# The half swap ahead of the cosine product, both copies of the turned probabilities on ScalarE, table products two heads behind their rows

## The chip, the core and the metric

The kernel runs on one core of a Trainium2 chip, as one launch. The metric is the time of that launch on the device in microseconds. Five engines run their own queues beside each other and wait for one another by semaphores: TensorE (PE; its weight loads PEld), VectorE (DVE), ScalarE (ACT), GpSimd (POOL) and SyncE (SP), which here only issues DMA transfers.

## What is computed

Two layers of the form x + s * silu(g) with a token mixer s and a mixture of experts g, on 4 sequences of 512 tokens with 256 features. The change lies in the stage that computes the second layer's attention, and beside it the tables of the second layer's experts. Cut to that:

```python
h = x * rsqrt(mean(x * x) + EPS) * norm_w
Q, K, V = lora_proj(h, ...)                # 16 heads of 128
Q = Q * cos + rotate_half(Q) * sin         # and K the same
scores = Q @ K.T / sqrt(DH)                # each query sees its last 64 keys
out = softmax(scores + mask) @ V
out = lora_proj(out, wo, ...)
# experts: softmax over 16, the best 4 of each token, sum of the chosen experts' outputs
```

## The kernel before

The profile numbers five stages; the attention one (its stage 4) runs from about 388 to 1068 us of the span. It is a hand-written software pipeline over 64 heads (`NH` = 4 sequences of 16), written out in full for each engine, and each engine works its queue strictly in the written order. In iteration `h` TensorE runs `project(h+2)` (Q into PSUM bank 0, K into bank 1, six matrix products each, line 983), `scores(h+1)` (line 1016), `turn_probs(h)` (transposes into banks 5 and 6, lines 1027 and 1029), `values` for a coming group of four heads (line 998), `attend(h)` (line 1042), and after each fourth head `output` (line 1057).

Between these stand the other engines:

- VectorE: `cosine(h+2, 0)` and `cosine(h+2, 1)` (line 1786, PSUM times the cosine table), `masked(h+1)` (line 1806, scale, mask and row minimum), its half of `probs_out(h)` (line 1819, bank 6), `turned(h+2)` (line 1792, cosine part plus sine part), `inverse(h+1)` (line 1814), then whatever token work is due, and the low half of the attended rows (line 1978), which the output product needs.
- ScalarE: `swap(h+2)` (lines 1375 and 1376: the two halves of the 128 partitions are exchanged, for Q and for K, four copies in all), its half of `probs_out(h)` (line 1381, bank 5), `exponentials(h+1)` (line 1399, four of them), `value_out` (line 1385) and `output_high` (line 1392).
- GpSimd: `sine(h+2)` (line 2157, twice), `normalized(h+1)` (line 2162).

`swap` waits for `cos_rd`, so VectorE's cosine product goes first; `project` of the next head waits for `swap_rd` to overwrite the banks. `attend(h)` waits for both halves of `probs_out(h)`.

Work of other tiles is laid into fixed heads. `SUM_AT` says in which head a tile's eight expert rows are summed (`summed`, then `finish` one head later on VectorE, `half_gate` on ScalarE, line 1331); after the last of four tiles `spreads`, `roots` and `scales` follow. `FOLLOW_AT` says when the tile is turned (line 953 on TensorE); ScalarE does `normed2` (lines 1342 and 1344) a head before and `turned_rows` (lines 1351 and 1352) a head after, and the router product (line 960) stands ahead of the scores. From `T0` = head 35 on, `tables` builds the expert tables on VectorE, and in heads 45 to 52 it makes one `chunk` a head: one-hot rows `ohhi1` (line 1853), their product with the column numbers `ohcol` (line 1856) and `ohlo1` (line 1857). ScalarE then multiplies `ohhi1` by the token number into `ohtok` (line 1451), and in the next head (`CHUNK0` = 46) TensorE multiplies `ohlo1` with `ohtok` and with `ohcol`, eight times each (lines 1010 and 1012), ahead of the scores; `masked` adds the result to `idxf` (line 1803).

Of the kernel before, what the change touches and what calls it, by code (L numbers as in the profile page):

```python
# [8 lines left out]
F16 = mybir.dt.float16  # L9
# [77 lines left out]
def build(nc, io, dbg):  # L87
    ctx = ExitStack()
    with ctx:
# [125 lines left out]
        class Landed:  # L215
# [62 lines left out]
        chosen, counted, counted_rd, exp5_in, exp5_done, chunk_in, tables_done = (  # L278
            sem(n) for n in ("chosen", "counted", "counted_rd", "exp5_in", "exp5_done", "chunk_in", "tables_done"))
# [17 lines left out]
        pt_rd = [loop_sem("pt_rd0", "act", 1, AHEAD), loop_sem("pt_rd1", "dve", 1, AHEAD)]  # L297
# [173 lines left out]
        colA = R6.take(P, NT * K1)  # L471
# [8 lines left out]
        ohtok = R6.take(P, 2, CHUNK, XT, dt=F16)  # L480
# [85 lines left out]
        CHUNK0 = T0 + 11  # L566
# [50 lines left out]
        def _(sp):  # L617
# [103 lines left out]
            for h in range(NH):  # L721
# [7 lines left out]
                if h == T0 + 20:  # L729
# [45 lines left out]
        def _(pe):  # L775
# [195 lines left out]
            def project(h):  # L971
# [7 lines left out]
                for s in range(2):  # L979
                    upto(pe, swap_rd, 2 * h + s - 2)  # L980
# [21 lines left out]
            def scores(h, u):  # L1002
# [3 lines left out]
                if 0 <= h - 1 - CHUNK0 < NCHUNK:  # L1006
                    c = h - 1 - CHUNK0
                    seen(pe, chunk_in, c)
                    for i in range(CHUNK):
                        pe.matmul(ps[4][:, 2 * KW:2 * KW + XT], ohlo1[:, c % 2, i], ohtok[:, c % 2, i], start=(i == 0), stop=False,  # L1010
                                  skip_group_check=True)
                        pe.matmul(ps[4][:, 2 * KW:2 * KW + XT], ohlo1[:, c % 2, i], ohcol[:, c % 2, i], start=False, stop=(i == CHUNK - 1),
                                  skip_group_check=True)
# [6 lines left out]
            def turn_probs(h):  # L1020
                upto(pe, pn_done, h)
                for half in range(2):
                    upto(pe, pt_rd[half], h - 1)
# [8 lines left out]
            def attend(h):  # L1032
# [4 lines left out]
                upto(pe, pt_rd[0], h)  # L1037
                for k in range(TPB):
                    if k == 1:
                        upto(pe, pt_rd[1], h)  # L1040
# [173 lines left out]
        def _(act):  # L1214
# [155 lines left out]
            def swap(h):  # L1370
                for s in range(2):
                    k = 2 * h + s
                    upto(act, cos_rd, k)
# [4 lines left out]
            def probs_out(h):  # L1378
                upto(act, pt_ps, 2 * h)
                upto(act, ot_ps, h - 1)  # L1380
                nc.scalar.activation(pT[:, 0, WIN:2 * KW], ps[5][:, WIN:2 * KW], ACT.Copy).then_inc(pt_rd[0], 1)  # L1381
# [34 lines left out]
            for h in range(NH):  # L1416
# [31 lines left out]
                if 0 <= h - T0 - 10 < NCHUNK:  # L1448
                    c = h - T0 - 10
                    act.wait_ge(picked, c + 1)  # L1450
                    nc.scalar.activation(flat(ohtok[:, c % 2]), flat(ohhi1), ACT.Copy, scale=pid[:, 0:1]).then_inc(chunk_in, 1)
# [69 lines left out]
        def _(dve):  # L1521
# [261 lines left out]
            def cosine(h, s):  # L1783
                upto(dve, proj_mm, 2 * h + s)
                upto(dve, rope_done, 2 * h + s - 2)
                nc.vector.tensor_tensor(qk_c[:, s], ps[s][:, :], cos, ALU.mult).then_inc(cos_rd, 1)  # L1786

            def turned(h, u, s):
                upto(dve, sin_done, 2 * h + s)
                upto(dve, sc_ps, h - 2)  # L1790
# [435 lines left out]
```

## Time and profile before

| | |
|---|---|
| time, median of 3 runs | 1406.01 us (1400.62 to 1410.79) |
| the profiled execution | 1407.52 us, span 1405.7 us, granted clock 0.926 |
| TensorE busy | 1182.0 us (84%), 6401 products |
| VectorE busy | 903.6 us (64%) |
| ScalarE busy | 651.5 us (46%) |
| GpSimd busy | 604.2 us (43%) |
| chain that ended last | PE 48%, DVE 14%, issue 9%, DMA 6%, ACT 6% |

The shares are means over all stages; the change touches only the attention stage, so what counts is which wait ends last there, head by head. A row of the timeline gives the start and the duration in us, the engine, the source line, the operation, what it writes and reads, how many instructions are merged (x12), and in brackets the engine's idle time before it with what released it.

### The profile page before, as it was taken

Reading aid. Unit: us, or ns where it says so; the run is one execution under the profiler, and the core shown is the slowest. Engines: PE = TensorE matmul, PEld = TensorE weight load, DVE = VectorE, ACT = ScalarE, POOL = GpSimd, SP = SyncE. Lnnn points to the kernel's source line nnn. Section 1 sums busy time; section 2 is a strip of 40 time slices with the busy share of each in tenths; the row PEclk is TensorE's granted clock in tenths of the full one; section 3 lists DMA queues with packets and bytes.
Section 4 is the critical chain, followed back from the end, with each engine's and each line's share of the span. In section 5 each row is a group of like instructions: output and inputs, shape, how many; then the busy total and the mean of one; then the engine's idle time right before and its main releaser. Section 6 shows DMA issues by size and latency. Waiting matters only on the chain.

```text
span 1405.7 us, 21792 instructions
## 1 busy us (share of the span) xinstructions
PE 1182.0 (84%) x6401; PEld 750.4 (53%) x6401; DVE 903.6 (64%) x2111; ACT 651.5 (46%) x1679; POOL 604.2 (43%) x549
## 2 busy tenths in 40 slices
PE   5927169792588899989989999889999899999998
PEld 3515144340355667566656566656765566666454
DVE  4875903586487767877876678777554444444476
ACT  2413023352465576666567555555654344444211
POOL 0368945461043334433334334343441377777200
PEclk9968689896699999999999999999998899999999
DMA  8167019997412021211201000002006433333261
GB/s 277 41 247 298 5 25 253 323 308 258 140 61 91 31 67 55 90 61 45 81 30 58 31 31 31 1 31 106 17 1 213 108 98 96 98 97 94 66 195 59
DMA packets 89930, 148.15 MB, mean 105 GB/s; under 512 B 11034, under 2 KB 61853, under 8 KB 87008
## 3 DMA queue, kind: packets, MB, share of 16 engines
q1 hardware_dynamic: 79072, 118.50, 25.7%
q0 software_dynamic: 10752, 28.33, 6.6%
q8 instruction: 55, 0.90, 0.3%
q14 instruction: 51, 0.42, 0.1%
HBM read 103.74 MB, written 45.15 MB: 106 GB/s over the span
## 4 chain that ended last, share of the span: by engine, by line
PE 48%; DVE 14%; issue 9%; DMA 6%; ACT 6%; POOLq 5%; POOL 4%; DVEq 4%; ACTq 2%; SPq 2%; PEld 0%
PE ps L983 7%; PE ps L1057 6%; PE ps L1164 5%; PE ps L1016 4%; POOLq L2112 3%; PE ps L1176 3%; PE ps L1106 2%; PE ps L1174 2%; ACT arena L1399 2%; PE ps L998 2%; DMA arena<-in_wdn 2%; PE ps L1042 2%; PE ps L1124 2%; DVEq L1809 2%; DMA arena<-in_w2T 2%
## 5 line engine op out<-in xcount | busy, mean ns | idle before, releaser
L2157 POOL TENSOR_TENSOR arena<-arena 128x512 f32<-128x512 f32 x128 | 161.0, 1268 | 350.9 <-ACT arena L1376 350.2
L983 PE MATMUL ps<-arena 128*128 128x512 f16 x768 | 180.5, 386 | 0.0
L2162 POOL TENSOR_TENSOR arena<-arena 128x768 f32<-128x768 f32 x64 | 104.8, 1638 | 110.1 <-DVE arena L1814 110.1
L1375 ACT ACTIVATE arena<-ps 64x512 f32<-64x512 f32 x128 | 75.9, 593 | 141.7 <-DVE arena L1786 138.0
L1399 ACT ACTIVATE arena<-arena 128x192 f32<-128x192 f32 x256 | 113.1, 444 | 13.4 <-DVEq L1809 12.3
L983 PEld LDWEIGHTS ps<-arena 128*128 128x128 f16 x768 | 76.3, 99 | 79.8 <-issue 5.5
L1792 DVE TENSOR_TENSOR arena<-arena 128x512 f32<-128x512 f32 x128 | 108.0, 883 | 5.9 <-POOL arena L2157 5.4
L1042 PE MATMUL ps<-arena 128*128 128x192 f32 (+1 forms) x512 | 93.6, 327 | 20.7 <-ACT arena L1381 20.3
L1786 DVE TENSOR_TENSOR arena<-ps,arena 128x512 f32<-128x512 f32 x128 | 85.4, 685 | 36.8 <-PE ps L983 36.0
L2177 POOL DMA_INDIRECT wvo<-xn_d,idx x80 | 77.8, 973 | 70.4 <-PE ps L1158 40.4
L1042 PEld LDWEIGHTS ps<-arena 128*128 128x128 f32 x512 | 88.3, 197 | 36.9 <-issue 29.4
L1057 PE MATMUL ps<-wvo,arena 128*128 128x256 f16 x768 | 94.4, 283 | 12.4 <-ACT arena L1385 6.8
L1016 PE MATMUL ps<-arena 128*128 128x192 f32 x512 | 97.2, 334 | 1.9 <-DVEq L1809 1.7
L998 PE MATMUL ps<-wvo,arena 128*128 128x512 f16 x384 | 95.2, 385 | 2.7 <-ACT arena L1385 2.7
L2181 POOL DMA_INDIRECT z_d<-wvo,put x80 | 80.9, 1011 | 31.5 <-issue 21.0
L1057 PEld LDWEIGHTS ps<-wvo,arena 128*128 128x128 f16 x768 | 75.6, 101 | 29.8 <-issue 9.6
L1016 PEld LDWEIGHTS ps<-arena 128*128 128x128 f32 x512 | 86.4, 193 | 8.6 <-DVEq L1809 2.2
L1164 PE MATMUL ps<-arena,wvo 128*128 x480 | 86.3, 317 | 0.4 <-issue 0.4
L2018 DVE SCALAR_TENSOR_TENSOR wvo<-ps,wvo 128x256 f16<-128x256 f32 x80 | 33.9, 424 | 80.2 <-ACT wvo L1478 80.2
L1806 DVE CUSTOM_DVE_ANT_0 arena<-ps,arena 128x192 f32<-128x192 f32 x256 | 75.8, 351 | 12.4 <-PE ps L1016 12.4
L1376 ACT ACTIVATE arena<-ps 64x512 f32<-64x512 f32 x128 | 75.3, 589 | 1.5
L1027 PE MATMUL ps<-ident,arena 128*128 128x128 f32 x256 | 68.1, 307 | 3.7 <-POOL arena L2162 3.5
(285 smaller groups left out, 2379.0 us busy)
## 6 DMA issues: line engine op xcount, KB each, us to landing
z_d<-wvo SPq DMA_DIRECT2D x4, 4096.0 KB, 28.6
arena<-z_d SPq DMA_DIRECT2D x16, 1024.0 KB, 5.8
arena<-wqk_d SPq DMA_DIRECT2D x16, 1024.0 KB, 5.0
arena<-in_wgu SPq DMA_DIRECT2D x32, 384.0 KB, 9.6
wvo<-z_d SPq DMA_DIRECT2D x16, 512.0 KB, 5.1
arena<-in_wdn SPq DMA_DIRECT2D x32, 192.0 KB, 13.3
arena<-in_w13T SPq DMA_DIRECT2D x4, 1408.0 KB, 13.1
wqk_d<-arena SPq DMA_DIRECT2D x4, 1024.0 KB, 4.1
```

Of the source, the lines that this page charges most:

```text
L983: last = pe.matmul(ps[s][:, :], wqk[gg][:, s * DC + c, w, hh * DH:(hh + 1) * DH], hx[bb][:, :, x, c * P:(c + 1) * P], start=(c == 0 and w ...
L998: last = pe.matmul(ps[2][:, :], hx[bb][:, q, x, c * P:(c + 1) * P], wvo16[:, UNITS + c * NG + g, w], start=(c == 0 and w == x), stop=(c == ...
L1016: last = pe.matmul(ps[3 + q // 2][:, (q % 2) * KW:(q % 2 + 1) * KW], qr[:, u, q * P:(q + 1) * P], kr[:, u, q * P:q * P + KW], start=True, ...
L1042: last = pe.matmul(ps[7][:, k * P:k * P + n], vv[gg][:, k, hh * DH:(hh + 1) * DH], flat(pT)[:, WIN + k * KW:WIN + k * KW + n], start=(k == ...
L1057: last = pe.matmul(ps[2 if half == 0 else 7][:, q * D:(q + 1) * D], oT[gg][:, x, hh, (2 * half + q) * P:(2 * half + q + 1) * P], wvo16[:, ...
L1164: last = pe.matmul(ps[bank][:, 0:2 * F1], lhs[:, x, c * P:(c + 1) * P], w13[:, bass.ds(e, 1), w, c * 2 * F1:(c + 1) * 2 * F1].rearrange("p ...
L1399: nc.scalar.activation(pp[u][:, q, P - WIN:2 * P], sm[:, q], ACT.Exp, bias=mn[:, q:q + 1], scale=-1.0, accum_out=rs[:, q:q + 1])
L1786: nc.vector.tensor_tensor(qk_c[:, s], ps[s][:, :], cos, ALU.mult).then_inc(cos_rd, 1)
L1792: nc.vector.tensor_tensor(dst, qk_c[:, s], qk_s[:, s], ALU.add).then_inc(rope_done, 1)
L2157: nc.gpsimd.tensor_tensor(qk_s[:, s], qk_s[:, s], sin, ALU.mult).then_inc(sin_done, 1)
L2162: nc.gpsimd.tensor_tensor(a, a, ri.unsqueeze(2).to_broadcast([P, TPB, KW]), ALU.mult).then_inc(pn_done, 1)
L2181: pool.indirect_dma_start(z1_d, bass.IndirectOffsetOnAxis(ap=put1[:, j:j + 1], axis=0), y1s[:, j % 4], None, bounds_check=NT * K1 * P - 1, ...
```

## The change

1. `swap` no longer waits for the cosine product but for the projection (`proj_mm`), and `cosine` waits for the swap (`swap_rd`). The next projection waits for `cos_rd`. `turned` waits for `cos_rd` too (its own engine's).
2. Both halves of `probs_out` are copied by ScalarE, under one semaphore, ahead of the exponentials; VectorE's copy is gone.
3. The table column carries the token number within its tile as well (`colA` = 128 (column + 1) + partition, for one chunk), so `ohtok`, ScalarE's product and eight of the sixteen table products a chunk are gone. What a later chunk adds to the index is put in afterwards: for chunks 1 to 7 `masked` makes `later` from the signs and adds it.
4. `CHUNK0` moves one head on: the products of a chunk stand two heads behind its rows. The closing table work and the batch loads that wait for it move one head on too (`k == 11 + NCHUNK`, `T0 + 21`).

```diff
-        CHUNK0 = T0 + 11
+        CHUNK0 = T0 + 12
...
                 for s in range(2):
-                    upto(pe, swap_rd, 2 * h + s - 2)
+                    upto(pe, cos_rd, 2 * h + s - 2)
...
-                    seen(pe, chunk_in, c)
+                    seen(pe, picked, c)
                     for i in range(CHUNK):
-                        pe.matmul(ps[4][:, 2 * KW:2 * KW + XT], ohlo1[:, c % 2, i], ohtok[:, c % 2, i], start=(i == 0), stop=False,
-                                  skip_group_check=True)
-                        pe.matmul(ps[4][:, 2 * KW:2 * KW + XT], ohlo1[:, c % 2, i], ohcol[:, c % 2, i], start=False, stop=(i == CHUNK - 1),
+                        pe.matmul(ps[4][:, 2 * KW:2 * KW + XT], ohlo1[:, c % 2, i], ohcol[:, c % 2, i], start=(i == 0), stop=(i == CHUNK - 1),
                                   skip_group_check=True)
...
             def swap(h):
                 for s in range(2):
                     k = 2 * h + s
-                    upto(act, cos_rd, k)
+                    upto(act, proj_mm, k)
                     upto(act, rope_done, k - 2)
...
-                nc.scalar.activation(pT[:, 0, WIN:2 * KW], ps[5][:, WIN:2 * KW], ACT.Copy).then_inc(pt_rd[0], 1)
+                nc.scalar.activation(pT[:, 0, WIN:2 * KW], ps[5][:, WIN:2 * KW], ACT.Copy).then_inc(pt_rd, 1)
+                upto(act, pt_ps, 2 * h + 1)
+                nc.scalar.activation(pT[:, 1, 0:2 * KW], ps[6][:, 0:2 * KW], ACT.Copy).then_inc(pt_rd, 1)
...
-                if 0 <= h - T0 - 10 < NCHUNK:
-                    c = h - T0 - 10
-                    act.wait_ge(picked, c + 1)
-                    nc.scalar.activation(flat(ohtok[:, c % 2]), flat(ohhi1), ACT.Copy, scale=pid[:, 0:1]).then_inc(chunk_in, 1)
...
             def cosine(h, s):
-                upto(dve, proj_mm, 2 * h + s)
-                upto(dve, rope_done, 2 * h + s - 2)
+                upto(dve, swap_rd, 2 * h + s)
...
                 if 0 < h - 1 - CHUNK0 < NCHUNK:
+                    c = h - 1 - CHUNK0
+                    nc.vector.tensor_scalar(later, ps[4][:, 2 * KW:2 * KW + XT], 0.0, float(CHUNK * P * c), ALU.is_gt, ALU.mult)
                     nc.vector.tensor_tensor(idxf, idxf, ps[4][:, 2 * KW:2 * KW + XT], ALU.add)
+                    dve.drain()
+                    nc.vector.tensor_tensor(idxf, idxf, later, ALU.add)
...
-            def probs_out(h):
-                upto(dve, pt_ps, 2 * h + 1)
-                upto(dve, ot_ps, h - 1)
-                nc.vector.tensor_copy(pT[:, 1, 0:2 * KW], ps[6][:, 0:2 * KW]).then_inc(pt_rd[1], 1)
...
-                if k == 10 + NCHUNK:
+                if k == 11 + NCHUNK:
```

The order of ScalarE's queue in one ordinary head, before (`ps0` and `ps1` hold Q and K, `ps5` and `ps6` the turned probabilities):

```order
L1375 ACTIVATE arena<-ps0 64x512 [waits rope_done,cos_rd]
L1376 ACTIVATE arena<-ps0 64x512
L1375 ACTIVATE arena<-ps1 64x512 [waits rope_done,cos_rd]
L1376 ACTIVATE arena<-ps1 64x512
L1381 ACTIVATE arena<-ps5 128x320 [waits ot_ps,pt_ps]
L1399 ACTIVATE arena<-arena 128x192 [waits rs_done,pt_ps,sm_done]
```

and of the change:

```order
L1373 ACTIVATE arena<-ps0 64x512 [waits rope_done,proj_mm]
L1374 ACTIVATE arena<-ps0 64x512
L1373 ACTIVATE arena<-ps1 64x512 [waits rope_done,proj_mm]
L1374 ACTIVATE arena<-ps1 64x512
L1379 ACTIVATE arena<-ps5 128x320 [waits ot_ps,pt_ps]
L1381 ACTIVATE arena<-ps6 128x384 [waits pt_ps]
L1399 ACTIVATE arena<-arena 128x192 [waits rs_done,pt_ps,sm_done]
```

The four half copies now wait for the projection, and a second copy of probabilities stands ahead of the exponentials. VectorE's queue from one head into the next in the table heads, before (`ps4` holds the table products; of the eight rows of the mask step one stands):

```order
L1786 TENSOR_TENSOR arena<-ps0,arena 128x512 [waits rope_done,proj_mm]
L1786 TENSOR_TENSOR arena<-ps1,arena 128x512 [waits rope_done,proj_mm]
L1803 TENSOR_TENSOR arena<-arena,ps4 128x80 [waits pe_done,sc_ps]
L1806 ISA arena<-ps3,arena 128x192
...
L1819 COPY arena<-ps6 128x384 [waits ot_ps,pt_ps]
L1792 TENSOR_TENSOR arena<-arena 128x512 [waits sc_ps,sin_done] x2
L1814 RECIPROCAL arena<-arena 128x4 [waits pn_done,pe_done]
L1853 TENSOR_TENSOR arena<-iota_bf,arena 128x640 [waits chunk_in]
L1856 TENSOR_TENSOR arena<-arena 128x640
L1857 TENSOR_TENSOR arena<-iota_bf,arena 128x1024
```

and of the change:

```order
L1781 TENSOR_TENSOR arena<-ps0,arena 128x512 [waits swap_rd]
L1781 TENSOR_TENSOR arena<-ps1,arena 128x512 [waits swap_rd]
L1800 TENSOR_SCALAR arena<-ps4 128x80 [waits pe_done,sc_ps]
L1801 TENSOR_TENSOR arena<-arena,ps4 128x80
L1803 TENSOR_TENSOR arena<-arena 128x80
L1806 ISA arena<-ps3,arena 128x192
...
L1788 TENSOR_TENSOR arena<-arena 128x512 [waits sc_ps,cos_rd,sin_done] x2
L1814 RECIPROCAL arena<-arena 128x4 [waits pn_done,pe_done]
L1847 TENSOR_TENSOR arena<-iota_bf,arena 128x640
L1850 TENSOR_TENSOR arena<-arena 128x640
L1851 TENSOR_TENSOR arena<-iota_bf,arena 128x1024
```

The copy is gone from VectorE's queue, the cosine products wait for ScalarE, the chunk waits for nobody, and two short steps have come ahead of the mask.

## Rows read from the trace of the kernel before

**Rows 1.** the waits view, TensorE, 388 to 1068 us: total us, times, longest us

```profile
PE ps L1042 <- ACT arena L1381: 20.3, 17, 2.4
...
PE ps L1057 <- ACT arena L1385: 6.8, 10, 1.0
```

**Rows 2.** the groups view, TensorE: count, busy us, mean ns, idle before and releaser

```profile
L1010 PE MATMUL ps<-arena 128*128 128x80 f16 x64 | 5.6, 201 | 11.6 <-ACT arena L1451 11.6
```

**Rows 3.** the timeline of one quiet head: start, duration, engine, line [idle before]

```profile
995.57 2.75 PE L983 MATMUL ps<-arena 128*128 128x512 f16 x12
...
997.06 0.69 DVE L1786 TENSOR_TENSOR arena<-ps,arena 128x512 f32<-128x512 f32 x1 [0.60 <-PE ps L983]
...
997.79 0.59 ACT L1375 ACTIVATE arena<-ps 64x512 f32<-64x512 f32 x1 [7.27 <-DVE arena L1786]
...
999.66 0.36 DVE L1806 CUSTOM_DVE_ANT_0 arena<-ps,arena 128x192 f32<-128x192 f32 x1 [0.61 <-PE ps L1016]
...
1000.30 0.44 ACT L1381 ACTIVATE arena<-ps 128x320 f32<-128x320 f32 x1
...
1000.92 0.46 ACT L1399 ACTIVATE arena<-arena 128x192 f32<-128x192 f32 x1 [0.18 <-DVEq L1809]
...
1001.05 0.56 DVE L1819 COPY arena<-ps 128x384 f32<-128x384 f32 x1 [0.19 <-PE ps L1029]
...
1002.89 0.60 ACT L1385 ACTIVATE arena<-ps 128x512 f32<-128x512 f32 x1
...
1003.40 2.75 PE L983 MATMUL ps<-arena 128*128 128x512 f16 x12
```

**Rows 4.** the timeline, TensorE, start of the output product at 989.9 us

```profile
989.94 1.14 PE L1057 MATMUL ps<-wvo,arena 128*128 128x256 f16 x9
...
991.30 4.43 PE L1057 MATMUL ps<-wvo,arena 128*128 128x256 f16 x39 [0.22 <-DVE arena L1978]
```

**Rows 5.** the timeline of a head in which VectorE comes late

```profile
839.72 0.68 DVE L1978 SCALAR_TENSOR_TENSOR arena<-ps,arena 128x512 f16<-128x512 f32 x1
...
840.32 1.28 DVE L1786 TENSOR_TENSOR arena<-ps,arena 128x512 f32<-128x512 f32 x2
...
841.03 0.59 ACT L1375 ACTIVATE arena<-ps 64x512 f32<-64x512 f32 x1 [4.64 <-DVE arena L1786]
...
843.80 0.45 ACT L1399 ACTIVATE arena<-arena 128x192 f32<-128x192 f32 x1
...
844.05 1.21 PE L1042 MATMUL ps<-arena 128*128 128x192 f32 x6 [2.38 <-ACT arena L1381]
```

**Rows 6.** the timeline between two heads that each turn a tile

```profile
744.08 2.75 PE L983 MATMUL ps<-arena 128*128 128x512 f16 x12
...
752.55 0.60 ACT L1392 ACTIVATE arena<-ps 128x512 f16<-128x512 f32 x1
...
753.07 2.75 PE L983 MATMUL ps<-arena 128*128 128x512 f16 x12
...
754.60 0.38 ACT L1352 ACTIVATE arena<-ps 128x256 f32<-128x256 f32 x1
```

**Rows 7.** the timeline of the table heads: their first projection, then one chunk

```profile
869.48 2.75 PE L983 MATMUL ps<-arena 128*128 128x512 f16 x12
...
909.63 0.24 DVE L1803 TENSOR_TENSOR arena<-arena,ps 128x80 f32<-128x80 f32 x1 [1.26 <-PE ps L1016]
...
913.05 0.79 DVE L1853 TENSOR_TENSOR arena<-iota_bf,arena 128x640 f16<-128x640 bf16 x1
913.92 1.93 DVE L1856 TENSOR_TENSOR arena<-arena 128x640 f16<-128x640 f16 x1
...
915.78 1.21 DVE L1857 TENSOR_TENSOR arena<-iota_bf,arena 128x1024 f16<-128x1024 bf16 x1
```

**Rows 8.** the timeline, GpSimd, one normalising product beside table work

```profile
846.11 2.96 POOL L2162 TENSOR_TENSOR arena<-arena 128x768 f32<-128x768 f32 x1 [1.31 <-DVE arena L1814]
```

More of the change, by code:

```diff
@@ L277, in build @@
         kept = [sem(f"kept{b}") for b in range(NB)]
-        chosen, counted, counted_rd, exp5_in, exp5_done, chunk_in, tables_done = (
-            sem(n) for n in ("chosen", "counted", "counted_rd", "exp5_in", "exp5_done", "chunk_in", "tables_done"))
+        chosen, counted, counted_rd, exp5_in, exp5_done, tables_done = (
+            sem(n) for n in ("chosen", "counted", "counted_rd", "exp5_in", "exp5_done", "tables_done"))
         tabs_in = sem("tabs_in")
@@ L296, in build @@
         pt_ps = loop_sem("pt_ps", "pe", 1, AHEAD)
-        pt_rd = [loop_sem("pt_rd0", "act", 1, AHEAD), loop_sem("pt_rd1", "dve", 1, AHEAD)]
+        pt_rd = loop_sem("pt_rd", "act", 1, AHEAD)
         ot_ps = loop_sem("ot_ps", "pe", 1, AHEAD)
@@ L470, in build @@
         hiA = R6.take(P, NT * K1)
-        colA = R6.take(P, NT * K1)
+        colA = R6.take(P, CHUNK)
+        later = R6.take(P, XT)
         etf = R6.take(1, XT)
@@ L479, in build @@
         ohlo1 = R6.take(P, 2, CHUNK, P, dt=F16)
-        ohtok = R6.take(P, 2, CHUNK, XT, dt=F16)
         ohcol = R6.take(P, 2, CHUNK, XT, dt=F16)
@@ L728, in _ @@
                     load_group(h // GH + 2)
-                if h == T0 + 20:
+                if h == T0 + 21:
                     sp.wait_ge(tables_done, 1)
@@ L1022, in turn_probs @@
                 for half in range(2):
-                    upto(pe, pt_rd[half], h - 1)
+                    upto(pe, pt_rd, 2 * h - 2 + half)
                     for q in range(2):
@@ L1036, in attend @@
                     upto(pe, op_rd, 2 * n - 1)
-                upto(pe, pt_rd[0], h)
+                upto(pe, pt_rd, 2 * h)
                 for k in range(TPB):
                     if k == 1:
-                        upto(pe, pt_rd[1], h)
+                        upto(pe, pt_rd, 2 * h + 1)
                     n = min(KW, SEQ - k * P)
@@ L1789, in turned @@
                 upto(dve, sin_done, 2 * h + s)
+                upto(dve, cos_rd, 2 * h + s)
                 upto(dve, sc_ps, h - 2)
@@ L1851, in chunk @@
                 at = slice(CHUNK * c, CHUNK * (c + 1))
-                seen(dve, chunk_in, c - 1)
                 nc.vector.tensor_tensor(ohhi1, iota_bf[:, 0:XT].unsqueeze(1).to_broadcast([P, CHUNK, XT]),
@@ L1855, in chunk @@
                 dve.drain()
-                nc.vector.tensor_tensor(ohcol[:, c % 2], ohhi1, colA[:, at].unsqueeze(2).to_broadcast([P, CHUNK, XT]), ALU.mult)
+                nc.vector.tensor_tensor(ohcol[:, c % 2], ohhi1, colA.unsqueeze(2).to_broadcast([P, CHUNK, XT]), ALU.mult)
                 nc.vector.tensor_tensor(ohlo1[:, c % 2], iota_bf[:, :].unsqueeze(1).to_broadcast([P, CHUNK, P]),
@@ L1915, in tables @@
                     nc.vector.tensor_scalar(hiI, dstI, 7, None, ALU.arith_shift_right)
-                    nc.vector.tensor_scalar(colA, iota[:, 0:NT * K1], 1.0, float(P), ALU.add, ALU.mult)
+                    nc.vector.tensor_scalar(colA, iota[:, 0:CHUNK], 1.0, float(P), ALU.add, ALU.mult)
                     dve.drain()
+                    nc.vector.tensor_scalar(colA, colA, pid[:, 0:1], None, ALU.add)
                     nc.vector.tensor_copy(loA, loI)
@@ L1959, in _ @@
                     masked(h + 1)
-                probs_out(h)
                 if ahead:
```

## The prediction

> **What bounds the kernel now.** The page first: TensorE is busy 84% of the span, but the change lies in the attention stage, so I read TensorE's waits there. Three matter: `attend` waits 20.3 us for ScalarE's copy of probabilities, `output` 6.8 us for `value_out` [rows 1], the table products 11.6 us for `ohtok` [rows 2]. The change aims at the first and the last and does nothing for the other.
>
> Then the timeline of a quiet head. The next projection starts 7.83 us after this one (995.57 to 1003.40), and TensorE waits for nothing. I call the start of the exponentials E. Here it is 5.35 us behind the projection, and `value_out` starts 1.97 us behind E [rows 3].
>
> In an output head that chain shows. `value_out` ends at 5.35 + 1.97 + 0.60, which is 7.9, as late as TensorE is done with `attend`; the output product starts behind it, about 8.05. It stops after nine pieces and waits 0.22 us for VectorE's low half, which hangs on the same chain [rows 4]. So in a quiet head E has slack; in an output head, and in one that turns a tile (it waits for `value_out` too), each delay of E goes to the end.
>
> Last, a head in which VectorE comes late. Its cosine products start at 840.32, the swap at 841.03, E is 843.80, and `attend` has waited 2.38 us [rows 5]. From the cosine start to E it takes 3.48 us, from the swap to E 2.77.
>
> **The change, part by part.**
>
> *Swap first, in a quiet head.* The swap may start when the cosine product now does (997.06), 0.73 us sooner. Four copies take 4 x 0.61 = 2.44, the second cosine product then 0.6 (two take 1.28 [rows 5]), the mask 1.26 (999.66 to 1000.92 [rows 3]): E is 4.3 behind the swap, at 1001.37. The new copy of 384 columns starts no sooner than VectorE's did, at 1001.05. Its price lies between the 0.44 us of 320 columns and the 0.60 of 512 [rows 3]; I take 0.49, nearest to the first, and E is about 1001.5. Both agree: E comes **0.55 us later in every quiet head**. `attend` doesn't mind, since VectorE's copy of 0.56 us ended as late. Three quiet output heads (15, 39, 59) each pay 0.55.
>
> *Where VectorE is late.* The swaps are done before it arrives. From the cosine start to E are then 1.28 + 1.26, 2.5 in place of 3.48, and `attend` no longer waits. But E, not `attend`, sets the next output, so of the 20.3 us most was slack that `output` hands back as a wait of its own.
>
> *Where ScalarE is late.* E came 2.77 behind the swap, now 4.3: 1.5 lost. That meets the heads that turn tiles. There `output_high`, `normed2` and `turned_rows` run without a gap from 752.55 to 754.98. The new ring is 1.97 + 0.6 + 2.43 + 4.3 = 9.3, and 0.1 for a step of VectorE's between the cosine products, against TensorE's 8.99 (744.08 to 753.07) [rows 6]: +0.4 in each of six such heads. Heads 9, 22 and 31, which come behind the square roots with ScalarE already late, pay up to the 1.5 and what they bring along: +1.2, +1.7 and +2.5.
>
> *The table products.* The eight of line 1010, with the eight of line 1012 in between, fill 5.6 / 8 = 0.7 us a head [rows 2], so eight fewer save 0.35. The wait for `ohtok` goes, and with it the chain from the chunk to the products. What remains is VectorE's own ring. From E: 1.97, 0.15 for the reciprocal, chunk 3.9 (913.05 to 916.99 [rows 7]), low half 0.6 (839.72 to 840.32 [rows 5]), cosines and mask 2.5, new index steps. Those are two more on 128x80 and a drain. They cost nothing if they hide in the wait for scores, up to 0.6 by the 0.24 of their neighbour [rows 7]; I take 0.45, since VectorE is the late one there. Sum 9.6 against 8.2 on TensorE, so about 1.5 of lateness per chunk head. Followed through: E is 5.9 in head 45, VectorE free 6.6 later, which is 4.7 into head 46, E there 7.2 and in output head 47 8.6. Behind that output it starts anew with 6.4 in head 48 and has 7.9, 9.4 and 11.0 by output head 51; the closing work brings 8.3 in head 55. All in place of 5.35.
>
> *Moved by one head.* The closing table work goes from head 53 to 54 (closer to output head 55, counted there). SP's batch loads, which wait for it, go from head 55 to 56; their shared weights are first read in head 61, five quiet heads or 39 us on. I cost that at nothing; without this cover it would be at most one head, 7.8.
>
> *GpSimd.* The sine products now run while VectorE does token or table work. The chunk's product of 640 elements took 1.93 us where the 1024 elements after it took 1.21 [rows 7]: it waited about 1.1 us for the normalising product beside it. The other way round that product took 2.96 us beside table work [rows 8]. So a collision costs whoever comes second. I expect it in small steps with drains between them (head 41, and the closing work in 54), one to two times 1.1, so 1.9 us each, and 0.35 in the index steps of heads 48 and 52. Between the chunk's last two products there is no drain, and I expect the sine to wait there.
>
> The Trainium skill says the same of the mechanism ("SBUF — State Buffer", Who interferes with whom): VectorE with two SBUF inputs and GpSimd share one port pair, and the second to issue blocks until the first has finished. The two rows agree with it. It speaks against this change, which brings GpSimd forward: by that rule the order of issue decides, and the sum is 1409 if VectorE's pair is in first, 1416 if the sine is (rival 1).
>
> **The sum by stretch** (heads start with line 983).
> - Heads 0 to 8: VectorE-late and ScalarE-late heads balance, +0.6.
> - Heads 9 to 35: 5.4 + 6 x 0.4 + 0.55, less 0.6 of `attend` waits: +7.8.
> - Heads 36 to 44: -2.6 (the 2.38 of head 42 and a little), -0.4 (the counts come sooner), +0.4 and +0.55 at the outputs, +1.9 for the port: -0.2.
> - Heads 45 to 55: now 995.57 - 869.48 = 126.1 [rows 3, 7]. Eight ordinary heads at 7.83 and three output heads at 13.68 (8.05 and 995.57 - 989.94 for the product) are 103.7; the lateness adds 3.3 + 5.65 + 2.95, products 1.8, port 2.6. That is 120.0: -6.1.
> - Heads 56 to the end: +0.55, and 0.6 where the last heads' chain runs through both copies: +1.1.
>
> Together +3.2, against the profiled execution's 1407.52: 1410.7. That run lies 1.5 above the median of the runs shown, 1406.01, so I forecast **1409**, 0.2% more. One per cent (14 us) is about what a measurement of this kernel can tell from no change, so this is none.
>
> **The rivals.**
> 1. *GpSimd gets between the chunk's products.* For it: the sine is ready about when the normalising product ends, while VectorE still waits. Against: in [rows 8] VectorE's undrained pair kept GpSimd out. Six chunk heads pay 1.1 each, all of it reaching an output: 1409 + 6.6, or 1416. Chance 0.20.
> 2. *VectorE keeps up in the table heads.* If its product costs 0.83 (1.93 less 1.1), because the normalising product is over or late, the ring is 8.5 and the lateness 0.4 a head: 6.6 less, 1402. With the rings of the turned tiles hidden as well (2.4) 1400. For: VectorE loses the 0.56 us copy everywhere. Against: the normalising product still starts beside the chunk. Chance 0.17.
> 3. *ScalarE becomes the bound.* Its ring in a quiet head is 1.97 + 1.0 (two copies of 512) + 4.3 = 7.3 against 7.83, a slack of about 0.55. If the handovers between ScalarE and VectorE, now two more in a row, cost over that together, every quiet head is longer. At 1.05 some 30 heads pay 0.5: 1424. For: ScalarE gets 0.49 us a head more. Against: the handover from cosine to swap in [rows 3], 997.75 to 997.79, is short. This is the slower side. Chance 0.08.
>
> That the waits of `attend` only move to `output` is part of the forecast, whose chance is 0.55.
>
> **Numbers.** Below 1396 lies little more than what rival 2 leaves out, above 1421 rival 3 and a worse rival 1, together under 0.2: the range is 1396 to 1421. Faster by over 1% (under 1392) needs all of rival 2 and more, 0.07. Slower by over 1% (over 1420) is rival 3 and the end of rival 1, 0.14. Within 1%: 0.79.
>
> **What the profile would show.** Right: the swap starts about 1.5 us behind the projection in quiet heads, E about 5.9, the period stays 7.83; `attend` waits under 6 us in all, `output` more than the 6.8 and the low half's share now; no wait ahead of the table products; heads 45 to 55 take about 120 us, heads 9 to 35 about 8 more than before. Wrong: a quiet head longer than 7.9 (rival 3); the chunk's third product well over its 1.21 us (rival 1); output heads 47 and 51 without a wait for `value_out` (rival 2). If heads 9 to 35 do not lengthen, my 4.3 from swap to E is wrong.

## The result, and the profile after

The changed kernel takes **1425.44 us** (median of 10 runs, 1420.17 to 1429.76) against 1404.83 of the kernel before (10 runs): ratio 1.0144, 95% interval 1.012 to 1.0167. It is slower by 1.4%, where 0.2% was forecast, and lies 4 us above the range. The span of the profiled execution grew from 1405.7 to 1424.9 us. Of these 19.2 us 17.8 lie in heads 0 to 60 of the attention stage (651.2 to 669.0, from the start of head 0 to the start of head 61); the rest lies ahead of them and behind them.

Where it went is read from the attention stage, cut at the same heads as in the prediction. The windows view, kernel before, then the changed kernel, one row each for heads 0 to 8, 9 to 35, 36 to 44, 45 to 55, 56 to 60 (window, its length, busy time of each engine with its instructions, granted clock of TensorE, DMA share, GB/s):

```profile
388.60:490.90 102.30, 87.82 (x467) 58.18 (x465) 81.06 (x188) 56.85 (x144) 40.89 (x29) 0.95 0.18 62
490.90:776.20 285.30, 267.19 (x1542) 185.29 (x1540) 213.89 (x561) 188.88 (x477) 111.50 (x82) 0.99 0.18 60
776.20:869.50 93.30, 84.59 (x470) 56.76 (x468) 70.60 (x185) 51.85 (x137) 36.69 (x27) 0.98 0.07 24
869.50:995.60 126.10, 113.66 (x726) 78.50 (x724) 94.28 (x222) 71.26 (x175) 47.80 (x34) 0.96 0.14 52
995.60:1039.80 44.20, 43.75 (x249) 30.24 (x247) 26.93 (x76) 27.94 (x73) 18.56 (x14) 1.00 0.00 1
```

```profile
391.50:494.30 102.80, 90.74 (x467) 60.33 (x465) 70.04 (x178) 60.51 (x151) 40.27 (x29) 0.90 0.18 62
494.30:793.10 298.80, 272.53 (x1542) 188.37 (x1540) 191.59 (x536) 199.72 (x504) 111.67 (x82) 0.97 0.17 57
793.10:887.50 94.40, 87.16 (x470) 58.63 (x468) 65.02 (x175) 55.52 (x146) 36.39 (x26) 0.95 0.07 23
887.50:1016.00 128.50, 114.22 (x661) 77.41 (x659) 98.18 (x227) 69.24 (x178) 55.76 (x34) 0.93 0.14 50
1016.00:1060.50 44.50, 43.86 (x250) 30.31 (x249) 24.13 (x71) 29.12 (x75) 18.59 (x14) 1.00 0.00 1
```

Against the forecast by stretch (+0.6, +7.8, -0.2, -6.1, about +1 to the end) it was +0.5, +13.5, +1.1, +2.4, +0.3. Two stretches carry the miss: heads 9 to 35, and the table heads 45 to 55, which got longer where they should have got shorter. The granted clock is lower in every stretch but the last, and that was in no term of my sum.

The waits of TensorE in the changed kernel's attention stage (total us, times, longest), against [rows 1]:

```profile
PE ps L1055 <- ACT arena L1385: 25.4, 14, 3.6
PE ps L1040 <- ACT arena L1379: 9.6, 7, 3.9
PE ps L953 <- ACT arena L1385: 7.7, 9, 2.5
PE ps L1025 <- POOL arena L2156: 6.1, 5, 2.1
```

`attend` (L1040) gave up half of its 20.3 us, and `output` (L1055) waits 25.4 us for `value_out` (L1385) where it waited 6.8: handed on, as forecast, though in another amount. A wait ahead of the table products is no longer in the list.

A quiet head (one that turns no tile, has no token or table work and no output product), the timeline from 1016.03 on, against [rows 3]:

```profile
1016.03 2.75 PE L983 MATMUL ps<-arena 128*128 128x512 f16 x12
...
1017.53 0.59 ACT L1373 ACTIVATE arena<-ps 64x512 f32<-64x512 f32 x1 [9.16 <-PE ps L983]
...
1020.05 0.69 DVE L1781 TENSOR_TENSOR arena<-ps,arena 128x512 f32<-128x512 f32 x1 [0.60 <-ACT arena L1374]
...
1021.47 0.49 ACT L1381 ACTIVATE arena<-ps 128x384 f32<-128x384 f32 x1 [0.48 <-PE ps L1027]
...
1021.91 0.46 ACT L1399 ACTIVATE arena<-arena 128x192 f32<-128x192 f32 x1
```

The swap starts 1.50 us behind the projection, the copy of 384 columns takes 0.49, and E is 5.88 (it was 5.35). The next projection starts at 1023.87, the period is still 7.83.

A chunk in the table heads, VectorE's timeline, against [rows 7]:

```profile
930.44 0.79 DVE L1847 TENSOR_TENSOR arena<-iota_bf,arena 128x640 f16<-128x640 bf16 x1
931.31 1.93 DVE L1850 TENSOR_TENSOR arena<-arena 128x640 f16<-128x640 f16 x1
933.16 2.29 DVE L1851 TENSOR_TENSOR arena<-iota_bf,arena 128x1024 f16<-128x1024 bf16 x1
```

The third product takes 2.29 us, not 1.21. GpSimd's sine pair ran beside it, and longer too:

```profile
932.78 3.80 POOL L2151 TENSOR_TENSOR arena<-arena 128x512 f32<-128x512 f32 x2 [0.22 <-ACT arena L1374]
```

And an output product, TensorE's timeline of head 55:

```profile
1003.01 1.46 PE L1040 MATMUL ps<-arena 128*128 128x192 f32 x8 [1.27 <-DVE arena L1972]
1008.02 8.18 PE L1055 MATMUL ps<-wvo,arena 128*128 128x256 f16 x48 [3.55 <-ACT arena L1385]
1016.03 0.38 PE L983 MATMUL ps<-arena 128*128 128x512 f16 x1
```

After a stop of 3.55 us the same 48 pieces take 8.18 us, where [rows 4] show 5.79 with a stop of 0.22 inside. The windows view has the granted clock of this stretch at 0.64, a mixture of the two levels, 1.2 and 2.4 GHz:

```profile
1008.00:1016.00 8.00, 7.98 (x48) 5.99 (x49) 1.38 (x2) 0.37 (x1) 0.96 (x1) 0.64 0.57 208
```

### The profile page after: what moved, and what is told of

Same layout as the page of the kernel before. It is cut to its first block, busy times and chain, and to the rows that moved or that the text cites. A ratio compares the mean times of both kernels' runs of the same rounds, so it can differ in the third digit from the quotient of the medians.

```text
span 1424.9 us, 21486 instructions
## 1 busy us (share of the span) xinstructions
PE 1195.3 (84%) x6337; PEld 756.7 (53%) x6337; DVE 865.2 (61%) x2062; ACT 671.5 (47%) x1735; POOL 611.4 (43%) x549
## 3 DMA queue, kind: packets, MB, share of 16 engines
q1 hardware_dynamic: 79072, 118.50, 25.4%
## 4 chain that ended last, share of the span: by engine, by line
PE 44%; DVE 12%; ACT 9%; issue 8%; DVEq 8%; DMA 5%; POOLq 5%; ACTq 4%; POOL 3%; SPq 2%; PEld 1%; PEldq 0%
PE ps L1055 7%; PE ps L983 6%; PE ps L1162 5%; DVEq L1809 4%; ACT arena L1399 4%; PE ps L1174 3%; POOLq L2106 3%; ACTq L1401 3%; PE ps L1172 2%; DMA arena<-in_wdn 2%; PE ps L1104 2%; ACT arena L1374 2%; PE ps L1122 2%; PE ps L1014 2%; PE ps L998 2%
## 5 line engine op out<-in xcount | busy, mean ns | idle before, releaser
L2151 POOL TENSOR_TENSOR arena<-arena 128x512 f32<-128x512 f32 x128 | 169.0, 1329 | 265.9 <-ACT arena L1374 265.2
L983 PE MATMUL ps<-arena 128*128 128x512 f16 x768 | 183.7, 391 | 0.0
L1055 PE MATMUL ps<-wvo,arena 128*128 128x256 f16 x768 | 101.0, 295 | 29.2 <-ACT arena L1385 25.4
L983 PEld LDWEIGHTS ps<-arena 128*128 128x128 f16 x768 | 77.3, 101 | 82.5 <-issue 10.0
L1040 PE MATMUL ps<-arena 128*128 128x192 f32 (+1 forms) x512 | 95.2, 332 | 13.2 <-ACT arena L1379 10.4
L1040 PEld LDWEIGHTS ps<-arena 128*128 128x128 f32 x512 | 91.4, 202 | 27.2 <-issue 14.4
L1055 PEld LDWEIGHTS ps<-wvo,arena 128*128 128x128 f16 x768 | 79.3, 106 | 49.5 <-issue 27.7
L1788 DVE TENSOR_TENSOR arena<-arena 128x512 f32<-128x512 f32 x128 | 83.9, 697 | 13.9 <-issue 13.9
```

The source lines that it names most:

```text
L983: last = pe.matmul(ps[s][:, :], wqk[gg][:, s * DC + c, w, hh * DH:(hh + 1) * DH], hx[bb][:, :, x, c * P:(c + 1) * P], start=(c == 0 and w ...
L1040: last = pe.matmul(ps[7][:, k * P:k * P + n], vv[gg][:, k, hh * DH:(hh + 1) * DH], flat(pT)[:, WIN + k * KW:WIN + k * KW + n], start=(k == ...
L1055: last = pe.matmul(ps[2 if half == 0 else 7][:, q * D:(q + 1) * D], oT[gg][:, x, hh, (2 * half + q) * P:(2 * half + q + 1) * P], wvo16[:, ...
L1788: nc.vector.tensor_tensor(dst, qk_c[:, s], qk_s[:, s], ALU.add).then_inc(rope_done, 1)
L2151: nc.gpsimd.tensor_tensor(qk_s[:, s], qk_s[:, s], sin, ALU.mult).then_inc(sin_done, 1)
```

## The experiments: one part at a time

The first question was which part costs. Four kernels on one chip. **swap_only** is the kernel before with the swap first:

```diff
-                    upto(pe, swap_rd, 2 * h + s - 2)
+                    upto(pe, cos_rd, 2 * h + s - 2)
...
-                    upto(act, cos_rd, k)
+                    upto(act, proj_mm, k)
...
-                upto(dve, proj_mm, 2 * h + s)
-                upto(dve, rope_done, 2 * h + s - 2)
+                upto(dve, swap_rd, 2 * h + s)
...
```

> The kernel before with the swap ahead of the cosine product and nothing else. Three theories of the 20 us that the change cost. T1, the order of swap and cosine product: wherever ScalarE or VectorE runs late the row of steps from the projection to the exponentials is longer, the output and the turns start later, TensorE stands longer there and its clock falls more often; this kernel then carries the loss, 1418 to 1430 us, with about twice the half-clock time of the kernel before (37.5 us) in the attention stage. T2, the table heads (chunks of products that meet the sine on GpSimd): this kernel has the old tables, so it stays at 1400 to 1410. T3, the second copy on ScalarE: it stays at 1400 to 1410 too.

**copies_only** is the kernel before with both copies on ScalarE:

```diff
+                upto(act, pt_ps, 2 * h + 1)
+                nc.scalar.activation(pT[:, 1, 0:2 * KW], ps[6][:, 0:2 * KW], ACT.Copy).then_inc(pt_rd, 1)
...
-                nc.vector.tensor_copy(pT[:, 1, 0:2 * KW], ps[6][:, 0:2 * KW]).then_inc(pt_rd[1], 1)
```

> The kernel before with both halves of the turned probabilities copied by ScalarE and nothing else. T1 (order of swap and cosine product): 1396 to 1408, since VectorE gives up 0.56 us a head and ScalarE gains about as much ahead of the exponentials. T2 (table heads): the same. T3 (second copy on ScalarE): 1415 or more.

**tables_only** has the change's table products alone:

```diff
-        CHUNK0 = T0 + 11
+        CHUNK0 = T0 + 12
...
-                    seen(pe, chunk_in, c)
+                    seen(pe, picked, c)
...
```

> The kernel before with the new table products alone (one product a column, two heads behind its rows, no copy by ScalarE for it). T1: 1390 to 1400, since the stops of TensorE ahead of the table products (11.6 us, [rows 2]) go. T2 (the table heads lose by the sine between VectorE's products of a chunk): 1405 to 1412, with the chunk's last product at 2.3 us in most chunks. T3: like T1.

**cosine_first** is the changed kernel with swap_only's diff turned round, so that the cosine product goes first again:

> The changed kernel with the cosine product put back ahead of the swap; copies and tables stay as changed. T1: the loss is gone, 1388 to 1402, and the half-clock time of the attention stage is back at 30 to 45 us. T2: 1415 to 1425, the table heads as long as in the changed kernel. T3: 1415 to 1425, the heads 9 to 35 as long as in the changed kernel.

Later came **swap_tables**, the changed kernel with the second copy on VectorE again:

> The changed kernel with the second half of the turned probabilities copied by VectorE again: swap first and new table products stay. The four runs so far: swap alone 1421.8, copies alone 1431.8, tables alone 1404.2, copies and tables 1427.8, all three 1425.4, before 1407.3. Theory A: the copy and the swap are two ways of making the same thing late, the start of the exponentials, and the later of the two sets it, so that their losses overlap; this kernel then still has the swap's loss, 1413 to 1422. Theory B: the copy is the loss and the swap only costs where tables are old: 1400 to 1409.

Measured (medians; ratio to the runs of before on the same chip with its interval; last column: start of head 0 to start of head 61, from the first products of L983 in each profiled execution, which leaves out the earlier stages):

| kernel | us | ratio | heads 0 to 60 |
|---|---|---|---|
| before | 1407.3 (first four), 1405.9 (swap_tables) | | 651.2 |
| changed | 1425.4 | 1.0144 (1.012 to 1.0167) | 669.0 |
| swap_only | 1421.8 | 1.0099 (1.0065 to 1.0134) | 659.6 |
| copies_only | 1431.8 | 1.0169 (1.0139 to 1.0199) | 675.9 |
| tables_only | 1404.2 | 0.9976 (0.9953 to 0.9999) | 645.3 |
| cosine_first | 1427.8 | 1.014 (1.01 to 1.0179) | 670.5 |
| swap_tables | 1417.6 | 1.0074 (1.0049 to 1.0098) | 660.9 |

T1's time holds for swap_only and T3's for copies_only, and each fails on the other's kernel; cosine_first, which T1 put at 1402 or less, came out as slow as the changed kernel. T1's second mark for swap_only, about twice the time at half clock, failed: the granted clock over heads 0 to 60 was 0.97 there, 0.98 in the kernel before, 0.95 in the changed one. For tables_only neither T1's range (1390 to 1400) nor T2's (1405 to 1412) was met. So both parts lose (theory A, in whose range swap_tables lies), and their losses don't add: alone 14.5 and 24.5 us, together with the tables 20.

In heads 0 to 60 swap_only is only 8.4 us over the kernel before; in its profiled execution the first projection of the stage starts 6.6 us later (378.15 against 371.54), ahead of all that the edit touches. The four kernels with the new tables show the overlap best: 645.3 us without swap and copy, 660.9 with the swap (+15.6), 670.5 with the copy (+25.2), 669.0 with both (+23.7), no more than the copy alone. The quiet head shows how they overlap. In copies_only (timeline):

```profile
1020.13 2.75 PE L983 MATMUL ps<-arena 128*128 128x512 f16 x12
...
1025.56 0.49 ACT L1383 ACTIVATE arena<-ps 128x384 f32<-128x384 f32 x1 [0.26 <-PE ps L1029]
1025.95 0.45 ACT L1401 ACTIVATE arena<-arena 128x192 f32<-128x192 f32 x1
```

E is 5.82 here by the second copy ahead of it, 5.88 in swap_only by the later mask, and 5.88 in the changed kernel with both: the later of two delays counts. In a head whose mask comes late, E was 1.10 us behind the mask's end before and is 1.48 in copies_only. And what VectorE was to gain by the copy it doesn't have to make, it loses waiting. The groups view, sum of the two products of the rotation, kernel before and copies_only (heads 0 to 63):

```profile
L1792 DVE TENSOR_TENSOR arena<-arena 128x512 f32<-128x512 f32 x127 | 107.3, 884 | 5.3 <-POOL arena L2157 4.9
```

```profile
L1794 DVE TENSOR_TENSOR arena<-arena 128x512 f32<-128x512 f32 x127 | 120.0, 983 | 30.7 <-POOL arena L2153 24.8 <-issue 5.8
```

It comes sooner, waits 24.8 us for GpSimd's sine instead of 4.9, and then takes 0.98 us instead of 0.88. In cosine_first the same group waits 27.0 us for the sine and takes 1.03. So putting the cosine product back gave nothing: with the copy on ScalarE, either order makes E late (5.82 in the quiet heads of cosine_first).

The tables alone gain 3 us. T2's mark, the chunk's third product at 2.3 us, is absent from tables_only, cosine_first and swap_only (at most 1.22 in all eight) and there in swap_tables (median 2.28): the collision needs the earlier swap and the new tables together. That fits the swap costing 8.4 us with the old tables and 15.6 with the new ones.

## The experiments: the clock, the output and the port

**after_keep** is the changed kernel with small unused products in eight of its long waits ahead of an output product, so that TensorE is busy through them (the diff); **before_keep** is the kernel before with 16 of them in each of six of its own:

```diff
+            STOPS = {0: 40, 1: 40, 4: 40, 6: 24, 7: 32, 11: 52, 12: 50, 13: 52}
                 upto(pe, ot_rd, n * GH + GH - 2)
+                for _ in range(STOPS.get(n, 0)):
+                    pe.matmul(ps[6][:, 2 * KW:2 * KW + P], ones_bf[:, :], ones_bf[:, :], start=True, stop=True, skip_group_check=True)
```

> The changed kernel with small unused products of TensorE (128 columns, 24 to 52 of them, into columns of a bank that nobody reads) in the long waits ahead of the output products of eight of the sixteen output stretches (heads 3, 7, 19, 27, 31, 47, 51, 55, where the changed kernel's TensorE stands 1.7 to 3.6 us). Theory C: most of the loss is the lower clock after these waits (in heads 3 and 7 the output products take 9.5 and 9.7 us in place of 5.55); with TensorE busy through them the time falls to 1405 to 1415 and the half-clock time of heads 0 to 60 from 64.9 us to 40 or less. Theory A alone (the waits themselves are the loss): 1421 to 1429, as the waits are as long as before.

> The kernel before with the same kind of small unused products (16 of them) in the waits ahead of its own longer-standing output products (heads 3, 7, 19, 27, 31, 43). Theory C said that the clock's falls are more in the changed kernel than before: then this gains less than the 11 us that the changed kernel gained, 1400 to 1406, and the difference of the two kernels with the clock held (1414.3 less this) is what the change costs without the clock: 8 to 14 us. If the kernel before loses as much to its clock as the changed one: 1393 to 1397.

after_keep took 1414.25 us (1.0059, 1.0034 to 1.0083), before_keep 1405.52 (0.9995, 0.9961 to 1.0028). Head 55 again, TensorE's timeline of after_keep:

```profile
993.54 1.46 PE L1040 MATMUL ps<-arena 128*128 128x192 f32 x8 [1.26 <-DVE arena L1976]
994.84 3.07 PE L1051 MATMUL ps<-ones_bf 128*128 128x128 bf16 x52
998.47 5.64 PE L1059 MATMUL ps<-wvo,arena 128*128 128x256 f16 x48 [0.56 <-ACT arena L1389]
```

The output starts at the same place in the head (13.29 us behind its projection, 13.37 before) and takes 5.64 instead of 8.18. Little else moved: from the projection to E, heads 44 to 55 agree to 0.02 us. So theory C is shown for these stops: heads 0 to 60 fall from 669.0 to 658.4, 8.1 of it in the eight heads whose stops were filled. In the kernel before the like gives 651.2 to 647.0, of which 2.8 is head 7 (20.45 to 17.61 us), and its median didn't move by more than its uncertainty. Of the 17.8 us that these heads grew by, about 10.6 less 4.2, or 6.4, is then clock; only about, since falls come and go between executions (tables_only ran head 7 in 17.61 us without any such products). The output products say the same: those of heads 31, 47, 51 and 55 are together 6.4 us longer in the changed kernel than in the kernel before. The other 11.4 us (658.4 against 647.0) are what the change costs with these stops filled in both kernels. Behind other stops, which nobody filled, the clock fell too, as behind the 1.91 us of `attend` in head 21 and the 2.05 us ahead of the turned tile in head 23 (granted clock 0.50 right behind each).

The stops themselves come from ScalarE's order: copies, exponentials, `value_out`, `output_high`. **after_outfirst** (from the changed kernel), **before_outfirst** (from the kernel before) and **tables_outfirst** (from tables_only) put `value_out` and `output_high` ahead of the exponentials in every fourth head, and VectorE's reciprocal behind the low half of the attended rows there:

```diff
-                if h + 1 < NH:
+                late = h % GH == GH - 1
+                if h + 1 < NH and not late:
                     exponentials(h + 1, (h + 1) % 2)
...
                 output_high(h)
+                if h + 1 < NH and late:
+                    exponentials(h + 1, (h + 1) % 2)
...
```

> The changed kernel with ScalarE's value copy and output copy put ahead of the exponentials in the heads that are followed by output products (every fourth), and VectorE's reciprocal behind its remainder there. If the waits ahead of the output products (25.4 us behind the value copy in the changed kernel) and the clock that falls behind them carry the loss: 1398 to 1412, and that wait under 8 us. If the late exponentials cost by the turns of the next head instead, those wait more and the time stays at 1420 to 1430.

> The kernel before with the value copy and the output copy ahead of the exponentials in every fourth head, and nothing else: with the new tables it was 1395.2. If the order at the output is worth about as much with the old tables (tables alone gave 3 us): 1396 to 1400. If it only pays together with the new tables: 1403 to 1408.

> The kernel before with the new table products and the same order on ScalarE and VectorE at the output products. Its waits there are 9.2 and 4.5 us with the tables alone; most of them gone, and the clock's falls behind them: 1388 to 1400. If late exponentials make the next head's turns wait: 1404 or more.

after_outfirst 1402.79 us (0.999, 0.9967 to 1.0014), heads 0 to 60 in 648.2; before_outfirst 1401.21 (0.9967, 0.994 to 0.9994), 641.6; tables_outfirst 1395.16 (0.992, 0.9884 to 0.9956), 639.1. before_outfirst lies between its two ranges (1396 to 1400 and 1403 to 1408), the other two in their first. In after_outfirst the wait for `value_out` ahead of the output is gone; the output stops for VectorE's low half instead, later and mostly shorter (the waits view; in the changed kernel 3.4 us in 3):

```profile
PE ps L1055 <- DVE arena L1975: 17.2, 15, 2.8
```

So heads 0 to 60 lost 20.8 us, more than the 17.8 that the change had added, with swap, copies and tables all in place and with E itself later at the outputs (8.53 against 5.88 in head 15): there the later exponentials cost by what stands behind them in ScalarE's queue. This is not all of the change's cost, since the kernel before gains 9.6 us by the same order (651.2 to 641.6): with it in both kernels the change still costs 6.6 us in these heads, and against tables_outfirst swap and copy cost 9.1.

**after_sinelate** holds GpSimd's sine until the chunk is made:

```diff
             for h in range(NH):
+                if 0 < h - T0 - 10 <= NCHUNK:
+                    pool.wait_ge(picked, h - T0 - 10)
                 if h + 2 < NH:
                     sine(h + 2)
```

> The changed kernel with GpSimd's sine products held, in the eight heads behind a chunk, until VectorE has made that chunk. Theory D: in the table heads the sine gets beside the last product of a chunk, which took 2.28 us in five of eight chunks in place of 1.21, and VectorE's ring there grows by 1.07 us a head; held, that product is at 1.21 in all eight, the exponentials start at 8 to 9 us in heads 47, 51, 55 (9.26, 12.22, 10.67 now), and the time falls by 4 to 9 us, to 1416 to 1421. If VectorE then only waits for the later sine, or if the ring is hidden by ScalarE: 1423 to 1428.

1420.37 us (1.0105, 1.0062 to 1.0149; the interval overlaps that of the changed kernel, so the gain rests on the trace), heads 45 to 55 in 123.1 instead of 128.5. The source view of the chunk's third product, changed kernel and after_sinelate (shortest, median and longest of eight):

```profile
L1851 DVE TENSOR_TENSOR arena<-iota_bf,arena x8: 1212/2284/2289, 898.1 to 981.0; 128x1024 f16<-128x1024 bf16 x8
```

```profile
L1851 DVE TENSOR_TENSOR arena<-iota_bf,arena x8: 1209/1212/1219, 901.9 to 981.5; 128x1024 f16<-128x1024 bf16 x8
```

**after_keep_sinelate** has both:

> The changed kernel with both the small products in the output waits and the held sine. In the table heads 45 to 55 (128.6 us) the one alone gave 123.3 and the other alone 123.1. If the port and the clock are two costs that add: 118 to 120 us for these heads, which is what was forecast, and 1405 to 1411 in all. If the clock's falls are only what the longer ring brings: 122 to 124 there, 1410 to 1416.

1409.53 us (1.0021, 1.0002 to 1.0041). Its windows row of heads 45 to 55:

```profile
880.50:999.50 119.00, 114.79 (x816) 82.28 (x815) 93.64 (x227) 69.33 (x178) 48.07 (x34) 1.00 0.16 55
```

119.0 us at full clock, where either alone gave 123: the two very nearly add (5.2 and 5.5 us alone, 9.6 together).

**after_valuefirst** moves `value_out` alone ahead of the exponentials, in the heads that turn a tile and have no output behind them:

```diff
+                first = bool(tiles_at(FOLLOW_AT, h)) and h % GH < GH - 1
+                if first:
+                    value_out(h // GH + 1, h % GH)
                 if h + 1 < NH:
                     exponentials(h + 1, (h + 1) % 2)
...
-                if h + GH < NH:
+                if h + GH < NH and not first:
                     value_out(h // GH + 1, h % GH)
```

> The changed kernel with ScalarE's value copy ahead of the exponentials in the eleven heads (9, 10, 12, 22, 24, 25, 31 left out where output products follow, 32, 33, 34) in which TensorE turns a tile of rows behind it. Theory E: heads 9 to 35 grew by 13.5 us where 7.8 were forecast because the turning of rows waits for the value copy, which is queued behind the later exponentials (waits of 0.43 to 2.47 us ahead of L953); with it first these waits go, heads 9 to 35 are 4 to 8 us shorter, the time 1417 to 1422. If something else made them long (the turned rows' own copies on ScalarE, TensorE's projection that waits for them in heads 10 and 23): within 2 us of the changed kernel's stretch.

1427.6 us (1.0158, 1.013 to 1.0187), heads 9 to 35 in 302.7 where they took 298.8. Head 9 of the changed kernel and heads 9 and 10 of after_valuefirst, TensorE's timeline:

```profile
494.31 2.75 PE L983 MATMUL ps<-arena 128*128 128x512 f16 x12
...
505.43 0.69 PE L953 MATMUL ps<-ident,arena 128*128 128x128 f32 x2 [2.47 <-ACT arena L1385]
...
506.34 1.06 PE L983 MATMUL ps<-arena 128*128 128x512 f16 x2
```

```profile
492.78 2.75 PE L983 MATMUL ps<-arena 128*128 128x512 f16 x12
...
501.28 0.38 PE L953 MATMUL ps<-ident,arena 128*128 128x128 f32 x2
...
501.72 2.75 PE L983 MATMUL ps<-arena 128*128 128x512 f16 x12
...
505.85 0.59 PE L960 MATMUL ps<-gtT,arena 128*128 128x17 f32 x4 [1.38 <-ACTq L1351]
```

Head 9 shrinks from 12.03 to 8.94 us, and head 22 as well (11.13 to 8.97). But where the wait was about 0.4 us nothing is won: head 12 falls from 9.36 to 8.71 and head 13 rises from 8.28 to 8.83. The exponentials now come later, and the next head's router products stop for the turned rows (L1351). One such stop, 3.25 us in head 26, brought a fall of the clock and a head of 16.0 us. Neither expected range was met: as a cure for the stretch theory E failed. That the value copy made heads 9 and 22 long is shown, the rest of the stretch is not.

**best** joins what paid: tables_outfirst, but with the old order in heads 11, 23 and 31, where it lengthened the first two (15.7 against 14.56 us), and `value_out` first in heads 9 and 22 alone.

> The kernel before with the new table products, the value copy and the output copy ahead of the exponentials at the output products where no tile of rows is turned, and the value copy alone ahead in heads 9 and 22. The order at the output cost 1.14 us in heads 11 and 23, which keep the old one here: 1390 to 1396. If the waits that go come back in the next head: 1396 to 1400.

1390.3 us, **0.9895 of the kernel before (0.9869 to 0.992)**, heads 0 to 60 in 635.7. It uses neither the swap first nor the second copy on ScalarE.

## Why the prediction was wrong

**Quiet heads: right.** Swap 1.50, E 5.88, period 7.83, copy 0.49: all as worked out. A quiet output head grew by 0.29 (13.68 to 13.97), not 0.55, as the stop of 0.22 inside the output [rows 4] went.

**Handed to the output: right in kind, wrong in size and price.** `attend` still waits 9.6 us (forecast under 6), `output` 25.4. I priced these stops at their own length alone.

**The first failed step: "Eight ordinary heads at 7.83 and three output heads at 13.68".** That counts every output product at the length it has at full clock. Behind stops of 3.3 to 3.6 us it took 6.9, 6.9 and 8.2 us in heads 47, 51 and 55, and in head 31, behind 2.14 us, 7.1 where it had been 5.6. (Heads 3 and 7, with 9.5 and 9.7 behind 2.56 us, are no part of the miss: they took 9.2 and 10.4 in the kernel before.) With TensorE kept busy in eight stops the time fell by 11 us. The page "TensorE: Matmul & The Clock Gate" of the Trainium skill says of a loop whose products wait for transfers (HAM oscillation) that the wait puts TensorE's clock back to half, so that the work behind it starts cold; head 55 agrees, with a granted clock of 0.64 behind the stop and 1.00 with it filled. A wait that went from `attend` to `output` was thus worth more than its length in its new place.

**The second: "Between the chunk's last two products there is no drain, and I expect the sine to wait there".** It got in in five of eight chunks, 1.07 us each: rival 1. Its price of 6.6 was near, 5.4 measured on the stretch and 5 on the median, though I gave it a chance of 0.20 only. [Rows 8] showed one order of issue, and I took it for the rule. The page "SBUF — State Buffer" of the Trainium skill (Who interferes with whom) says that the second to issue waits; the traces agree, as the sine pair, which started 0.38 us ahead of the chunk's third product, took 3.80 us and VectorE's products beside it 1.93 and 2.29. My ring of 9.6, from one E to the next in the chunk heads, was 10.1 to 10.6, and 9.1 to 9.8 with the sine held. With both causes away the stretch took 119.0 us, 1 less than the 120.0 forecast, which still held 2.6 for the port elsewhere; E in head 55 came at 10.2 instead of 8.3 even so, and that these cancel is luck.

**The third, smaller: heads 9 to 35, "+7.8".** Heads 12, 24, 32, 33 and 34 paid 0.37 to 0.43, as forecast (8.99 to 9.36 or 9.42). Heads 9, 22 and 31 paid 2.1, 1.0 and 2.8. Not followed were heads 10 and 23 (+1.5, +1.9), head 21 (+1.2) and the pair 29 and 30 (+1.6), into which ScalarE's lateness ran on. With the output stops filled the stretch is 297.1, 11.8 over before: 4 us of the lateness was missed. How it ran on can be read from heads 29 and 30 of the changed kernel (rows of the timeline):

```profile
715.07 0.59 ACT L1373 ACTIVATE arena<-ps 64x512 f32<-64x512 f32 x1
...
719.37 0.45 ACT L1399 ACTIVATE arena<-arena 128x192 f32<-128x192 f32 x1 [1.05 <-DVEq L1809]
...
721.29 0.18 DVE L1814 RECIPROCAL arena<-arena 128x4 f32<-128x4 f32 x1 [0.47 <-ACTq L1401]
...
726.77 0.21 ACT L1334 ACTIVATE st<-st 128x8 f32<-128x8 f32 x1 [3.05 <-DVE st L1731]
...
727.01 0.59 ACT L1373 ACTIVATE arena<-ps 64x512 f32<-64x512 f32 x1
...
730.02 2.29 PE L1040 MATMUL ps<-arena 128*128 128x192 f32 x8 [3.87 <-ACT arena L1379]
```

In head 29 E comes 4.30 us behind the swap, as worked out (2.77 before). VectorE's reciprocal waits for these exponentials and starts 12.14 us behind the head's projection, where it was 10.99 and waited for nobody. VectorE's token work stands behind it, ScalarE's square root (L1334) waits for that work, and the swap of head 30 stands behind the root; `attend` then waits 3.87 us for ScalarE's copy. No run tested this by itself, and how much of the 4 us it makes in the other heads stays open; after_valuefirst removed one wait and got another.

Together the first two are worth about 16 us: without them the changed kernel takes 1409.5 us (after_keep_sinelate). That this is the forecast to the microsecond is luck: against the kernel before its heads 9 to 35 are 14.5 us longer, not 7.8, and heads 0 to 8 are 2.2 shorter, not 0.6 longer. Rival 3 did not come: no quiet head is longer than 7.84. Rival 2 did not either.

What I also had not seen is that swap and copy each cost alone and overlap. My sum charged the copy nothing in quiet heads since E was late by the swap. That is true there, and would have made dropping either part look free; only the runs of one part each showed what each costs.

## To carry to other kernels

A wait that is moved from a short product to the head of a long one is not the same wait: ask what runs behind the stop, since it may run at a lower clock. When an engine gets a step earlier, list what it will now run beside, in both orders of issue. And look at what stands in the queue behind a step that gets later; a copy that others wait for belongs ahead of it. Here that order was worth 20.8 us in the changed kernel's heads 0 to 60, more than the three parts had cost there, and 9.6 in those of the kernel before.

## What I had not expected of the hardware

The same stop does not always bring the clock down: in head 19 TensorE stood 2.69 us in both the changed kernel and after_valuefirst, and the output behind it took 5.55 us in the one and 6.86 in the other. So nearly equal schedules differ by microseconds between executions; head 7 of the kernel before and of tables_only, with every offset up to the output's start the same, took 20.45 and 17.61 us. Such offsets agree to 0.02 us, and the length of a product behind a stop does not.

A collision at the port cost both sides: VectorE's product lost 1.07 us and GpSimd's pair 1.2 (3.80 against 2.57 in a quiet head), though neither had waited for the other by a semaphore.
